# Spreading the bf16 parts of Q and K across partitions in six DMAs from a doubled buffer, with the first loads in another order

### What is the reference?

```python
# x: (32, 256, 128) fp32, 16 heads of width 8
x = x + layernorm(attn(layernorm(x)))
x = x + layernorm(moe(layernorm(x)))

def attn(x):
    h = x + positional_encoding
    q, k, v = (reshape(h @ W + b, heads) for W, b in ((Wq, bq), (Wk, bk), (Wv, bv)))
    scores = einsum("bshd,bthd->bhst", q, k) / sqrt(8)
    y = h + einsum("bhst,bthd->bshd", softmax(scores), v) @ Wo + bo
    return layernorm(y) * gamma + beta
# moe: 8 experts; each takes the 64 tokens of a batch with the highest affinity, gated silu MLP of width 512
```

### What was edited?

- One batch's spread is six DMAs, one for each product, in place of twelve. Each reads all 128 partitions of `qk_part` and writes 16 partitions of `qks` (row n, n+8, n+16, ...: two half-heads of 64 rows with stride 8).
- The six parts of Q and K are placed in `qk_part` in another order (`QPLACE`, `KPLACE`), so that the Q part and the K part of three of the six products lie side by side: their pieces are 1 KB and not twice 512 bytes. Before, one product had that.
- `qk_part` is doubled; ACT waits for the spread of two batches back.
- The rows of a product are now every eighth row, so that PE contracts over all 64 rows; the 16 unused rows of a half are set to zero once, by DVE (buffers 0 and 1) and POOL (2 and 3).
- The first loads are split over the queues of SP and ACT, with semaphores of their own. `vst`, `nm_part` and `iota` are filled during step -4. The expert weights, until now three transfers a step in steps -5 to 2, are loaded two transfers a step in steps 0 to 3 and 24 to 31.

```diff
-MROW = NPROD * DH
+QPLACE = (0, 2, 4)
+KPLACE = (5, 3, 1)
...
-            qk_part = sa("qk_part", [P, 6, S], BF16)
+            qk_part = sa("qk_part", [P, 2, 6, S], BF16)
...
                     sp.dma_start(x_in[:, 0], x_rows(x, 0, 0)).then_inc(x_loaded[0], 16)
-                    for dst, src in ((wq_sb, Wq), (wk_sb, Wk), (wv_sb, Wv), (wo_sb, Wo), (gate_sb, gate)):
-                        sp.dma_start(dst[:], src).then_inc(small_loaded, 16)
...
-                    sp.dma_start(pe_sb[:], pe_tab.rearrange("(t p) d -> p t d", p=P)).then_inc(small_loaded, 16)
+                    for dst, src in ((wq_sb, Wq), (wk_sb, Wk)):
+                        sp.dma_start(dst[:], src).then_inc(qkw_loaded, 16)
+                    sp.dma_start(pe_sb[:], pe_tab.rearrange("(t p) d -> p t d", p=P)).then_inc(pe_loaded, 16)
...
+                            if isinstance(q, int) and 4 * q + c in (-3, -1):
+                                sp.wait_ge(zero_done, 2 if 4 * q + c == -3 else 3)
...
-                                for f in range(2):
-                                    sp.dma_start(qks[HALF * f + n * DH:HALF * f + (n + 1) * DH, cc],
-                                                 qk_part[HALF * f:HALF * (f + 1), qpart:4 + kpart:3 + kpart - qpart]
-                                                 ).then_inc(spread[cc], 16)
+                                qp, kp = QPLACE[qpart], KPLACE[kpart]
+                                sp.dma_start(qks[n::DH, cc], qk_part[:, cc % 2, qp:kp + 1:kp - qp] if kp > qp else
+                                             qk_part[:, cc % 2, qp:kp - 1 if kp else None:kp - qp]).then_inc(spread[cc], 16)
...
-                    pool.memset(vst[:], 0.0).then_inc(v_done, 1)
-                    pool.memset(nm_part[:], 0.0).then_inc(consts, 1)
...
-                    pool.wait_ge(small_loaded, 16 * NSMALL)
...
+                    def zeros():
+
+                        pool.memset(vst[:], 0.0).then_inc(v_done, 1)
+                        pool.memset(qks[:, 2:].bitcast(F32), 0.0).then_inc(zero_done, 1)
+                        pool.memset(nm_part[:], 0.0).then_inc(consts, 1)
+                        pool.iota(iota[:], pattern=[[1, S]], base=0, channel_multiplier=0,
+                                  allow_small_or_imprecise_dtypes=True).then_inc(consts, 1)
...
+                        if on(q, c, -4):
+                            zeros()
+                        if on(q, c, -3):
+                            pool.wait_ge(consts, 7)
+                            pool.wait_ge(rest_loaded, 16 * NREST)
+                            pool.wait_ge(bvo_done, 2)
...
+                    for dst, src in ((bq_sb, bq), (bk_sb, bk)):
+                        for f in range(2):
+                            act.dma_start(dst[HALF * f:HALF * (f + 1)], src.rearrange("(d f i a) -> f d i a", f=2, i=HH, a=1)[f]
+                                          ).then_inc(bias_loaded, 16)
+                    act.dma_start(bv_col[:], bv.rearrange("(d a) -> d a", a=1)).then_inc(rest_loaded, 16)
+                    for dst, src in ((wo_sb, Wo), (wv_sb, Wv), (gate_sb, gate)):
+                        act.dma_start(dst[:], src).then_inc(rest_loaded, 16)
...
+                    LOAD_STEPS = tuple(range(0, LOOP0)) + tuple(range(LOOP0 + 4 * NLOOP, LOOP0 + 4 * NLOOP + 8))
...
-                        if isinstance(q, int) and 0 <= 4 * q + c - FIRST < E:
-                            act.wait_ge(small_loaded, 16 * NSMALL)
-                            load_expert(4 * q + c - FIRST)
                         slot(q, c, 0)
+                        if isinstance(q, int) and 4 * q + c in LOAD_STEPS:
+                            k = LOAD_STEPS.index(4 * q + c)
+                            for dst, src in expert_loads[2 * k:2 * k + 2]:
+                                act.dma_start(dst, src).then_inc(w_loaded, 16)
...
-                            if has_prior(b3, c3, 1):
-                                pb, pc = batch(b3, c3, -1)
-                                act.wait_ge(spread[pc], add(32 * NPROD * pb, 32 * NPROD))
+                            if has_prior(b3, c3, 2):
+                                pb, pc = batch(b3, c3, -2)
+                                act.wait_ge(spread[pc], add(16 * NPROD * pb, 16 * NPROD))
...
-                            nc.scalar.copy(qk_part[:, 0::3], qk[:]).then_inc(part0_done, 1)
+                            nc.scalar.copy(qk_part[:, c3 % 2, 0::5], qk[:]).then_inc(part0_done, 1)
...
+                    for n in range(2):
+                        dve.memset(qks[:, n].bitcast(F32), 0.0).then_inc(zero_done, 1)
...
-                    pe.wait_ge(consts, 7)
-                    pe.wait_ge(small_loaded, 16 * NSMALL)
+                    pe.wait_ge(consts, 5)
+                    pe.wait_ge(rest_loaded, 16 * NREST)
...
-                                    rows = slice(HALF * f, HALF * f + MROW)
+                                    rows = slice(HALF * f, HALF * (f + 1))
```

More of the change, by code:

```diff
@@ L268, in build @@
             misc = ps("misc", [P, 512], F32, actx)
-            small_loaded = sem("small_loaded")
+            qkw_loaded, bias_loaded, pe_loaded, rest_loaded = (sem(n) for n in ("qkw_loaded", "bias_loaded", "pe_loaded", "rest_loaded"))
             x_loaded = [sem(f"x_loaded{n}") for n in range(2)]
@@ L292, in build @@
             gam_done, bet_done, x1_done = sem("gam_done"), sem("bet_done"), sem("x1_done")
-            bvos_done = sem("bvos_done")
-            NSMALL = 14
+            bvos_done, zero_done = sem("bvos_done"), sem("zero_done")
+            NREST = 7
             def x_rows(src, q, c):
@@ L314, in _ @@
                     sp.dma_start(x_in[:, 0], x_rows(x, 0, 0)).then_inc(x_loaded[0], 16)
-                    for dst, src in ((wq_sb, Wq), (wk_sb, Wk), (wv_sb, Wv), (wo_sb, Wo), (gate_sb, gate)):
-                        sp.dma_start(dst[:], src).then_inc(small_loaded, 16)
-                    sp.dma_start(bv_col[:], bv.rearrange("(d a) -> d a", a=1)).then_inc(small_loaded, 16)
-                    for dst, src in ((bq_sb, bq), (bk_sb, bk)):
-                        for f in range(2):
[L320 to L323, removed]
-                    sp.dma_start(pe_sb[:], pe_tab.rearrange("(t p) d -> p t d", p=P)).then_inc(small_loaded, 16)
+                    for dst, src in ((wq_sb, Wq), (wk_sb, Wk)):
+                        sp.dma_start(dst[:], src).then_inc(qkw_loaded, 16)
+                    sp.dma_start(pe_sb[:], pe_tab.rearrange("(t p) d -> p t d", p=P)).then_inc(pe_loaded, 16)
                     def run(q, c):
@@ L382, in _ @@
                                            pattern=[[-1, P]], channel_multiplier=1).then_inc(consts, 1)
-                    pool.memset(vst[:], 0.0).then_inc(v_done, 1)
-                    pool.memset(nm_part[:], 0.0).then_inc(consts, 1)
-                    pool.iota(iota[:], pattern=[[1, S]], base=0, channel_multiplier=0,
-                              allow_small_or_imprecise_dtypes=True).then_inc(consts, 1)
-                    pool.wait_ge(small_loaded, 16 * NSMALL)
[L390 to L393, removed]
+                    def zeros():
[4 more added lines that the diff above has]
+                                  allow_small_or_imprecise_dtypes=True).then_inc(consts, 1)
                     def rsqrt(n, b, c):
@@ L437, in run @@
                             pool.wait_ge(part0_done, nth(b3, c3, 1, 1))
-                            pool.tensor_tensor(out=qk_rest[:], in0=qk[:], in1=qk_part[:, 0::3], op=ALU.subtract
+                            pool.tensor_tensor(out=qk_rest[:], in0=qk[:], in1=qk_part[:, c3 % 2, 0::5], op=ALU.subtract
                                                ).then_inc(rest_done, 1)
@@ L470, in run @@
                             pool.wait_ge(norm_done[0], nth(b4, c4, 2, 2))
+                            if on(q, c, -4):
+                                pool.wait_ge(pe_loaded, 16)
                             if has_prior(b4, c4, 2):
@@ L474, in run @@
                                                ).then_inc(h_done, 1)
+                        if on(q, c, -4):
+                            zeros()
[3 more added lines that the diff above has]
+                            pool.wait_ge(bvo_done, 2)
+                            for t in range(ST):
+                                pool.tensor_copy(bvos[:, t], bvo[:]).then_inc(bvos_done, 1)
+                            pool.wait_ge(bvos_done, ST)
                         if live(b3, c3):
                             pool.wait_ge(part1_done, nth(b3, c3, 1, 1))
-                            pool.tensor_tensor(out=qk_part[:, 2::3], in0=qk_rest[:], in1=qk_part[:, 1::3], op=ALU.subtract
+                            pool.tensor_tensor(out=qk_part[:, c3 % 2, 4:0:-3], in0=qk_rest[:], in1=qk_part[:, c3 % 2, 2:4], op=ALU.subtract
                                                ).then_inc(part2_done, 1)
@@ L492, in _ @@
                 def _(act):
[L493 to L497, removed]
```

(39 more changed lines are left out.)

### What did one profiled run look like?

The page is one execution under the profiler, slowest core; times in us unless marked ns, Lnnn a source line. Parts: engine busy times, 40 slices in busy tenths (PEclk is TensorE's granted clock), DMA queues, the critical chain, the costliest instruction groups (busy, mean ns, idle before and its releaser), DMA issues. The chain is left out here.

```text
span 1113.7 us, 28051 instructions
## 1 busy us (share of the span) xinstructions
PE 956.3 (86%) x9758; PEld 635.2 (57%) x9758; DVE 717.5 (64%) x1695; ACT 600.5 (54%) x1068; POOL 481.6 (43%) x1013
## 2 busy tenths in 40 slices
PE   1378998898979888979999845999999989999995
PEld 1144444454444444544444424788788878888885
DVE  1357877787777778777777857764844664465333
ACT  2146776776667676767776736522631452244222
POOL 4233765665566566666665443500700250044005
PEclk9999989999999999999999967999999999999998
DMA  4647545554555545455454002000210030012002
GB/s 135 96 88 112 77 73 71 75 71 71 66 71 67 74 66 75 68 73 69 76 70 65 30 29 81 2 1 11 63 43 2 16 92 11 1 36 61 1 1 58
DMA packets 101146, 62.65 MB, mean 56 GB/s; under 512 B 7744, under 2 KB 99008, under 8 KB 101056
## 3 DMA queue, kind: packets, MB, share of 16 engines
q1 hardware_dynamic: 94528, 55.15, 30.7%
q10 hardware_dynamic: 6528, 6.29, 2.7%
HBM read 23.66 MB, written 12.58 MB: 33 GB/s over the span
## 5 line engine op out<-in xcount | busy, mean ns | idle before, releaser
L661 DVE TENSOR_REDUCE nm<-ps_s 128x4 f32<-128x1024 f32 x256 | 312.5, 1221 | 81.5 <-PE ps_s L779 78.4
L506 ACT ACTIVATE probs<-ps_st 128x1024 f32<-128x1024 f32 x256 | 262.0, 1024 | 43.9 <-PE ps_st L766 40.3
L794 PE MATMUL ps_av<-probs,vst 128*32 128x256 f32 x2048 | 170.5, 406 | 57.0 <-ACT probs L506 54.9
L1152 ACT ACTIVATE silu<-ps_g 128x512 f32<-128x512 f32 x128 | 76.7, 599 | 185.7 <-PE ps_g L1339 185.4
L1264 DVE TENSOR_TENSOR hid<-silu,ps_u 128x512 f32<-128x512 f32 x128 | 87.8, 688 | 129.6 <-PE ps_u L1339 124.5
L761 PE MATMUL ps_st<-qks 48*128 48x256 bf16 x1024 | 134.2, 282 | 0.0
L766 PE MATMUL ps_st<-nmT,picker 64*128 64x256 bf16 x1024 | 132.7, 279 | 0.0
L779 PE MATMUL ps_s<-qks 48*128 48x256 bf16 x1024 | 105.2, 285 | 25.0 <-DMA qks<-qk_part 13.3
L1071 POOL TENSOR_TENSOR xn_lo<-xn_rows,xn_hi 128x256 fp32r<-128x256 f32 x32 | 23.9, 752 | 220.4 <-ACT xn_hi L1127 220.4
L1351 PE MATMUL ps_d<-wd_sb,hid 128*64 128x128 f32 x2048 | 115.3, 273 | 2.2 <-DVE hid L1264 2.2
L1351 PEld LDWEIGHTS ps_d<-wd_sb,hid 128*64 128x64 f32 x2048 | 111.5, 137 | 7.5 <-issue 5.7
(11 more groups left out here) (174 smaller groups left out, 1847.5 us busy)
## 6 DMA issues: line engine op xcount, KB each, us to landing
qks<-qk_part SPq DMA_DIRECT2D x384, 64.0 KB
x_in<-x SPq DMA_DIRECT2D x32, 128.0 KB, 6.7
x_res<-x SPq DMA_DIRECT2D x32, 128.0 KB, 6.0
x_scratch<-x SPq DMA_DIRECT2D x32, 128.0 KB, 7.0
xn_scratch<-xn SPq DMA_DIRECT2D x32, 128.0 KB, 1.7
xn_rows<-xn_scratch SPq DMA_DIRECT2D x32, 128.0 KB, 2.1
x_rows<-x_scratch SPq DMA_DIRECT2D x32, 128.0 KB, 2.1
out<-res SPq DMA_DIRECT2D x32, 128.0 KB, 1.9
```

The costliest lines, as they stand in the source:

```text
L506: nc.scalar.activation(probs[:, u % 4], ps_st[u % 2][:], ACT.Exp, scale=SCALE).then_inc(exp_done, 1)
L661: dve.tensor_reduce(out=heads2[:, :, pair:pair + 2], in_=ps_s[:], axis=AX.X, op=ALU.max, negate=True).then_inc(max_done, 1)
L794: last = nc.tensor.matmul(ps_av[32 * g:32 * g + 32, f], vst[:, c, kt, HH * f + i], probs[:, u % 4, g], start=(s2 == 0 and kt == 0), stop=( ...
L1152: nc.scalar.activation(silu[:, n % 2], ps_g[n % 2][:], ACT.Silu).then_inc(silu_done, 1)
```

### What were the times without the change?

| | |
|---|---|
| median of 3 runs | 1113.13 us (1109.56 to 1115.6) |
| profiled execution: its time, its span | 1115.46 us, 1113.7 us |
| PE busy | 956.3 us (86%) |
| DVE busy | 717.5 us (64%) |
| ACT busy | 600.5 us (54%) |
| POOL busy | 481.6 us (43%) |
| mean granted TensorE clock | 0.958 |
| DMA queue of SP (q1) | 94528 packets, 55.15 MB, 30.7% of 16 engines' span |

### What happened to the run time?

The kernel now needs 7.9% less time.

The changed kernel takes 1025.76 us (median; 1024.39 to 1027.52), the kernel before 1114.19 us beside it. The ratio is 0.9214, with a 95% interval of 0.9182 to 0.9246: 88 us less.

The account below looks back on a forecast made before the run. The prediction took PE to bound the kernel, before and after, with its idle time one wait for probs. It summed 1113 - 55 (steady part) - 12 (start) = 1046 us, with a range of 1026 to 1076.

Parts of the forecast that it names:

- What bounds the kernel: Steady part: PE, busiest engine, idles 2.1 us per batch waiting for probs; 27 batches give 57 us; PE stays the bound.
- the clock: Steady part: matmuls after each stall run slower-clocked; an estimated 0.3 us per batch, 8 us in all.
- The deduction for late transfers: Steady part: with a shorter period the spread will not everywhere land in time; 55 us counted of the 65.
- what follows attention: Second half of the kernel, from 700 us on: untouched by the change.
- the doubled buffer: ACT's cast into qk_part: asking for the spread of two batches back gives back 2.1 us of PE idleness per batch.
- The start: Expert loads move behind step 0, transfers have fewer pieces, first loads wait less; zeroing costs part; 12 us net gain.
- the first loads' shorter wait: Start: the first loads' wait at 12.37 us gets shorter; part of the 12 us net.
- The way to a slower kernel: Six transfers land later, PE waits 2.1 us or more per batch, zeroing delays start 8 us: 1121 us up; slower 0.03.

### Why the forecast direction held and the gain was larger

The main cause: before, ACT waited for the slow transfers of one batch before it could cast the next batch's part 0 into the same buffer (74.0 us in all), PE then waited for ACT's `probs` (54.9 us), and its matmuls behind these stalls ran at a lower clock (22.3 us in all). In the changed kernel the transfers write partitions that lie eight apart in place of eight neighbours; that alone takes the kernel from 1117.13 us (one run) to 1028.01 us, and the second buffer adds nothing to it.

**What bounds the kernel: held.** The forecast said that PE's idle time in the steady part was one wait: ACT stood before its cast into `qk_part` until the transfers of the batch before had landed, and PE then stood for `probs`. On the page, PE's idle time before the `ps_av` matmuls fell from 57.0 to 1.7 us, 55.3 us, and the forecast's 57 us for it (27 batches of 2.1 us) was that size. That size is the same whichever part of the change removes the wait, so it is no evidence for the part that the forecast named. Between 150 and 450 us PE was then busy 99.9% of the time.

**The step that failed in size: the clock.** The forecast gave 0.3 us per batch, 8 us in all, for the slow clock after each stall. The same 9758 matmuls took 22.3 us less PE time (956.3 to 934.0 us), all of it between the first and the last `ps_st` matmul (511.7 to 489.4 us), and the granted clock of the steady part went from 0.94 to 0.96 up to 1.00. After one stall of 4.1 us the mean granted clock was 0.60 for 3.7 us. The forecast had seen such matmuls (0.42 us per pair, then 0.28) but spread only a small sum over the batches. It could have been read from the windows: a mean clock of 0.94 is 6% short of full speed, so 0.06 x 18.75 = 1.1 us per batch at most, less what fell on idle time; measured were 22.3 / 32 = 0.7 us.

**The deduction for late transfers: not needed.** The forecast took 10 us off the steady part because the spread would not land in time everywhere at a shorter period. After the change PE waited for transfers only once, 1.6 us, at the start. From the first to the last `ps_st` matmul the kernel took 77.9 us less, where the forecast had 55: 14.3 us from the clock and the 10 us of this deduction were missing, and the waits were forecast 1.4 us too large (57 us, 55.6 measured). The start gave 10.0 and not 12 us, and what follows attention, which the forecast left as it was, 2.3 us (466.8 us; the other runs have up to 469.6 there). That makes the 90.2 us by which the profiled span fell, against 67 forecast; by the medians it is 88.4 us (1114.19 to 1025.76).

**Which part of the change did it: the forecast named one of two.** It said that the doubled buffer removes the wait. That buffer does remove it, with the old twelve transfers: 1038.6 us. But with the new transfers and one buffer the kernel takes 1026.62 us, the same as the changed kernel within the intervals, and with both undone 1117.13 us (one run), within the 1108.6 to 1118.45 us of the kernel before beside it. So in the kernel as changed, the transfers' speed alone is enough, and the second buffer is idle insurance. The forecast counted no speed for the transfers in the steady part.

**What made the transfers fast: not their number, not the 1 KB pieces, but which partitions they write.** Twelve transfers of 64 KB in the old pieces, written to eight partitions that lie eight apart in place of eight neighbours, with one buffer, gave 1028.01 us. With equal packets and bytes, a packet took 33 ns in place of 60, the queue's share fell from 31.4% to 19.0%, and the rate while the spread ran rose from 57 to 66 GB/s to 91 to 107 GB/s. The higher rate is SP's own: it issued twelve transfers of 64 KB in 7.93 us, 99 GB/s, and an x load issued behind them landed in 2.1 us, where behind the slow transfers it took 6.6 us. Halving the number of transfers and doubling the pieces gave only 2.3 us more, at the start. The Trainium skill, SBUF — State Buffer, section "Door 1: The DMA port swizzle", maps partitions to ports in groups of four, with partition p and p + 32 on one port, and gives about 27 GB/s per port. By it, eight neighbours reach two ports, an estimated 54 GB/s, and the trace's 57 to 66 lie a little above that; eight partitions in steps of eight reach four ports, an estimated 109 GB/s, which SP's pace of 99 GB/s stays under. In the changed kernel the six transfers write 16 partitions over both halves; single 1 us slices of its DMA view reach over 200 GB/s:

```profile
GB/s 0 123 48 165 204 116 0 164 230 73 165 24 0 0 0 0 0 131 74 174 197 80 0 182 211 156 107 0 0 0 0 0 31 116 136 184 189 0 118 249
```

That the ports are the reason is an inference from that section and these rates; what the runs show is that the step between the written partitions decides.

**The start: 12 us forecast, 10.0 measured, by other shares.** The first `ps_st` matmul moved from 70.6 to 60.6 us. With transfers and buffer put back 2.4 us of it are left; so the other 7.6 us are the first spreads' speed and, by 0.5 us, the buffer (67.7 us with the old transfers and two buffers, 68.2 with one). The first spread took 17.5 us before (23.32 to 40.81), 15.1 with the old transfers in the new order of loads (23.65 to 38.79), 10.1 with the stride (23.65 to 33.77) and 8.2 as changed (23.65 to 31.88). The forecast expected the first loads' shorter wait to bring the whole chain forward; the first spread was issued no earlier than before, because DVE's copy into `bv_wide`, 0.22 us before, took 6.85 us, from 10.67 to 17.52, beside POOL's two zero fills (10.23 to 17.19), and PE's first matmul waited for it, until 17.67 and not 13.01 us. With POOL made to wait for the bias first, the copy took 0.23 us, PE started at 11.18 us and the first `ps_st` came 2.4 us earlier still; the time of 1023.56 us is not clear of the changed kernel's by the intervals. The Trainium skill, SBUF — State Buffer, section "Who interferes with whom", states that a VectorE copy can use two ports, and is then wholly blocked by a GpSimd instruction that was issued before it; the 6.85 and 0.23 us agree with that.

**The way to a slower kernel: didn't come.** The six large transfers land 2.4 us after their issue, and the zero fills cost the start no more than the loads gave it.

**What stays open.** Loading the expert weights early again gave 1028.31 us, ratio 0.9226 (0.9191 to 0.9261) against 0.9214 (0.9182 to 0.9246): in the trace they seem to cost the first spread some 2 us, in the time nothing is clear of the intervals. Whether a change with the doubled buffer and neither new loads nor new transfers would give more than the 1038.6 us with the new loads wasn't tried. Nor was it tried what the strided transfers would reach if SP issued faster, or whether another step between the partitions is as good, so the ports stay an inference. The kernel with old transfers and one buffer was run once.

### What carries over to other kernels?

Where an engine waits for a buffer that transfers still read, look at the transfers' rate before buying a second buffer: both remedies can suffice alone, and their gains don't add. A transfer that writes a few neighbouring partitions can be slow although bytes, packets and number are modest; a packet time of 60 ns where others of the same size take about 30 shows it, and laying the same rows out with a stride cost PE nothing here, although it then contracts over zero rows too. And price a stall of PE with the slow clock behind it: here 22 us of busy time came on top of 55 us of idle time.

### What did the runs show that was not expected?

- Eight neighbouring partitions written at once: 57 to 66 GB/s and 60 ns per packet; eight in steps of eight: 91 to 107 GB/s and 33 ns, with the same packets, and that rate is the pace at which SP issued them.
- A DVE copy of 128x128 fp32 that takes 0.22 us took 6.85 us beside two POOL fills of 3.51 us, and ended with them; started ahead of them it took 0.23 us.
- PE contracting over 64 rows and not 48 cost nothing: the `ps_s` matmuls' median was 269 ns before and 270 after.
- The granted clock rose from 0.94 to 1.00 with PE busier, 1808 and not 1521 matmuls in 150 us: what had lowered it was the idle time, not the load. Over the steady part it was 0.99 or 1.00 in all four kernels without the stalls that were measured so (as changed, with one buffer, with the old transfers and two buffers, with twelve strided transfers), and 0.95 with the stalls put back.
